# Layer 0's attention heads and its mixture of experts joined into one block

**Trace summary.** How to read it: one execution, slowest core, us unless ns; L and a number is a source line. 1 busy time by engine, 2 the same in 40 slices (tenths; PEclk the granted TensorE clock), 3 DMA queues, 4 the chain that set the end, 5 groups by cost and what they waited for, 6 DMA issues and landing times. The chain is left out here.

```text
span 453.6 us, 6290 instructions; the slowest of 8 cores (444.0 to 453.6 us)
## 1 busy us (share of the span) xinstructions
PE 360.3 (79%) x1950; PEld 262.9 (58%) x1950; DVE 277.0 (61%) x583; ACT 222.4 (49%) x553; POOL 224.7 (50%) x253
## 2 busy tenths in 40 slices
PE   5655786998987978699969697786777988886796
PEld 3533454564564645477748485565655756564596
DVE  3731784568568565204989898676843586877232
ACT  3532345657565556416371716466542655555430
POOL 1524650686966971043959593140303788684000
PEclk9885896998989888989989999986956996989899
DMA  7230111105000000052363605016000000000000
GB/s 196 77 116 1 47 38 33 39 21 130 37 13 4 12 14 13 1 184 97 118 207 90 216 3 181 0 63 217 13 2 0 1 14 14 14 14 0 1 2 23
DMA packets 14721, 25.71 MB, mean 57 GB/s; under 512 B 2640, under 2 KB 8152, under 8 KB 14560
## 3 DMA queue, kind: packets, MB, share of 16 engines
q1 hardware_dynamic: 12672, 23.24, 16.5%
q10 hardware_dynamic: 2016, 2.07, 1.6%
HBM read 25.02 MB, written 0.28 MB: 56 GB/s over the span
## 5 line engine op out<-in xcount | busy, mean ns | idle before, releaser
L291 POOL TENSOR_SCALAR all_lut_leaf<-all_lut_bit,all_lut_steps,all_lut_table 128x288 f32<-128x288 int32 x128 | 82.6, 659 | 28.6 <-DVE all_lut_bits L282 23.6
L870 ACT ACTIVATE hd_probs<-hd_s_ps,hd_negmax 128x128 f32<-128x128 f32 (+2 forms) x96 | 51.7, 542 | 61.9 <-DVE hd_negmax L935 61.5
L935 DVE TENSOR_REDUCE hd_negmax<-hd_s_ps 128x1 f32<-128x128 f32 (+2 forms) x96 | 46.1, 504 | 35.4 <-PE hd_s_ps L792 17.6
L305 DVE COPY_PREDICATED all_lut_leaf<-all_lut_bits,all_lut_leaf 128x1152 f32<-128x1152 uint8 (+2 forms) x48 | 56.9, 1186 | 5.1 <-POOL all_lut_leaf L291 4.4
L800 PE MATMUL hd_t_ps<-all_identity,hd_probs 128*128 128x128 f32 x256 | 42.8, 293 | 19.8 <-ACT hd_probsT L877 18.3
L800 PEld LDWEIGHTS hd_t_ps<-all_identity,hd_probs 128*128 128x128 f32 x256 | 30.1, 148 | 38.0 <-issue 25.9
L877 ACT ACTIVATE hd_probsT<-hd_t_ps 128x128 f32<-128x128 f32 (+1 forms) x64 | 26.2, 442 | 31.2 <-PE hd_t_ps L800 31.1
L788 PE MATMUL hd_s_ps<-at0i_KE,hd_QE 128*128 128x128 f32 (+3 forms) x64 | 31.1, 605 | 10.6 <-POOL at0i_KO L1002 10.6
L997 POOL TENSOR_TENSOR hd_RS<-hd_RS,at0i_sin 128x512 f32<-128x512 f32 x16 | 20.4, 1272 | 38.5 <-DVE hd_RS L930 37.9
L324 POOL TENSOR_TENSOR all_lut_weights_lo<-all_lut_leaf,all_lut_weights_hi 128x288 fp32r<-128x288 f32 x16 | 13.3, 829 | 49.6 <-ACT all_lut_weights_hi L316 49.6
L929 DVE TENSOR_TENSOR all_gate<-hd_fold_ps,at0i_cos 128x512 f32<-128x512 f32 x16 | 11.0, 690 | 31.4 <-PE hd_fold_ps L78 31.4
(11 more groups left out here) (310 smaller groups left out, 1021.3 us busy)
## 6 DMA issues: line engine op xcount, KB each, us to landing
weights_to_fold<-in_fold SPq DMA_DIRECT2D x8, 640.0 KB, 4.3
at0i_stage_fold<-in_fold SPq DMA_DIRECT2D x8, 448.0 KB, 3.5
at_moe_raw_up<-in_w_up SPq DMA_DIRECT2D x8, 256.0 KB, 3.3
at_moe_raw_gate<-in_w_gate SPq DMA_DIRECT2D x8, 256.0 KB, 4.4
at_moe_raw_down<-in_w_down SPq DMA_DIRECT2D x8, 256.0 KB, 2.9
all_lut_index<-in_index ACTq DMA_DIRECT2D x14, 144.0 KB, 2.2
at0i_stage_plain<-in_plain SPq DMA_DIRECT2D x8, 192.0 KB, 3.1
moe_prob_b<-probs SPq DMA_DIRECT2D x1, 1024.0 KB, 5.1
```

The costliest lines, as they stand in the source:

```text
L291: nc.gpsimd.tensor_scalar(g["leaf"][:, i, :], g["bit0"][:], g["steps"][:, i:i + 1], g["table"][:, 2 * i:2 * i + 1], ALU.mult, ALU.add).the ...
L305: nc.vector.copy_predicated(at[:, :, 0, :], mask, at[:, :, gap, :]).then_inc(lut.level_done, 1)
L870: nc.scalar.activation(PR[:, h % BACK, starts[i]:starts[i + 1], :], score(h, i).rearrange("p (j n) -> p j n", j=SEES[i]), ACT.Exp, bias=NM ...
L935: nc.vector.tensor_reduce(NM[:, h % BACK, i:i + 1], score(h, i), AX.X, ALU.max, negate=True).then_inc(s.max_done, 1)
```

**Timings so far.**

| | before |
|---|---|
| time, median of 3 runs | 455.42 us (454.52 to 455.48) |
| the profiled execution | 455.41 us |
| its span, slowest core (core 1) | 453.6 us (the cores: 444.0 to 453.6) |
| mean granted TensorE clock, core 1 | 0.887 of full speed (the cores: 0.887 to 0.912) |
| busy, share of core 1's span | PE 79%, DVE 61%, POOL 50%, ACT 49% |
| barrier waits of PE (L110), each once | 4.5, 3.0, 2.5, 2.2, 2.2 us |
| low part of a weight tile on POOL (L1096) | 1279 ns, mean of 8 |
| UL of an expert on DVE (L1225) | 742 ns, mean of 16, two per expert |

**Task.**

```python
def _L0_attn_ref(x, ...):                 # 16 heads, causal, head width 128 (64 + 64 with rope)
    ...
    attn = jax.nn.softmax(scores, axis=-1)
    out = jnp.einsum('bhqk,bhkd->bhqd', attn, v)
    out = out.transpose(0, 2, 1, 3).reshape(b, s, H * HD)
    return out @ Wo

def _moe_forward(x, ...):                 # 7 routed experts, top 2, and one shared expert
    ...
    probs = jax.nn.softmax(masked, axis=-1)
    u = jnp.einsum('nh,ehi->eni', xt, Wup) + bup[:, None, :]
    g = jax.nn.silu(jnp.einsum('eni,eij->enj', u, Wgate) + bgate[:, None, :]) * u
    eo = jnp.einsum('enj,ejh->enh', g, Wdown) + bdown[:, None, :]
    out = jnp.einsum('ne,enh->nh', probs, eo)
    ...                                   # the shared expert is added

x = L0_attn_x
xn = _layernorm(x, axis=-1)
s = _L0_attn_ref(xn, ...)
g = _silu(_L0_ffn_ref(xn, ...))
x = x + s * g
# layer 1: attention again, and a feed-forward part whose weights are looked up in a table of 16
```

**Patch.** The heads of layer 0 and the experts become one block. There is no clearing of semaphores and no barrier between them. The experts' tiles are placed at fixed offsets over memory of the heads' stage that is free by then, and their PSUM banks are those of the heads, so waits on the heads' semaphores guard the reuse. On TensorE the turning of the routing probabilities goes behind head 13's scores; the projection of pairs 0 to 3 goes between the transposes of heads 12 and 13; up(0) goes in two halves behind transposes of head 14, pairs 4 and 5 behind those of head 15, and pair 6 behind the last values. Then follow gating(0), the projection of pair 7, up(1), up(2), gating(1), down(0) and so on as before. ScalarE and GpSimd split the first two experts' up and gate weights during the last heads, and VectorE makes expert 0's UL and UP there. The decoding of the three chunks starts beside experts 1, 3 and 5 in place of 0, 2 and 4. The work itself is the same.

```diff
--- before.py
+++ after.py
     def __init__(self, nc, name, last=False):
-        self.nc, self.name, self.last, self.stack, self.sems = nc, name, last, ExitStack(), []
+        self.nc, self.name, self.last, self.stack, self.banks, self.sems = nc, name, last, ExitStack(), ExitStack(), []
 
     def __enter__(self):
         return self
 
     def __exit__(self, *error):
+        self.banks.close()
         self.stack.close()
         if self.sems and not self.last and not any(error):
             self.nc.clear_and_free_semaphores(self.sems)
...
     def ps(self, name, shape):
-        return self.stack.enter_context(self.nc.psum_tensor(f"{self.name}_{name}", shape, F32))
+        return self.banks.enter_context(self.nc.psum_tensor(f"{self.name}_{name}", shape, F32))
...
             st.outs, st.folded = halves(g["OUTS0"], SEQ), halves(g["FOLDED0"], D)
+            region = -(-nc.sbuf_base // 32) * 32
             with Stage(nc, "at0i") as inner:
                 latent_buffers(inner, st, 0)
 
                 g["fold"] = inner.sb("stage_fold", [P, 2, sum(FOLD[0].values())])
                 g["plain"] = inner.sb("stage_plain", [P, 2, sum(PLAIN[0].values())])
                 start(nc, a, g, lut, staged, moe, st)
-                heads(nc, a, g, lut, staged, 0, st, moe)
-            experts(nc, a, g, lut, moe, st, ahead)
+                heads(nc, a, g, lut, staged, 0, st, moe, lambda k, sem, folds: Experts(k, a, g, lut, moe, st, ahead, sem, folds, region))
...
         spread_at = lambda p: TILES * 2 * (p + 1) + p
+        if layer == 0:
+            k.banks.close()
+            rest = follow(k, s, folds)
         block = k.stack.enter_context(nc.Block())
...
         @block.sync
@@ -738,6 +742,7 @@
                 for e in range(2):
                     for n in ("up", "gate"):
                         load_expert(sp, a, moe, n, e)
+                rest.sync(nc, sp)
 
         @block.tensor
         def _(pe):
@@ -839,16 +844,34 @@
                 if ahead and layer == 0:
                     keys(p + 1)
                 scores(h, TILES - 1)
+                if layer == 0 and h == HEADS - 3:
+                    rest.tensor_probs(nc, pe)
                 if h >= 2:
                     for i in range(TILES // 2, TILES):
                         turn(h - 2, i)
+                        if layer == 0 and h >= HEADS - 2:
+                            rest.tensor_project(nc, pe, 2 * (h - HEADS + 2) + i - TILES // 2)
             spread(PAIRS - 2)
             values(PAIRS - 2)
-            for h in (HEADS - 2, HEADS - 1):
-                for i in range(TILES):
-                    turn(h, i)
-            spread(PAIRS - 1)
-            values(PAIRS - 1)
+            if layer == 0:
+                for m in range(DC):
+                    for i in range(TILES // 2):
+                        turn(HEADS - 2, m * TILES // 2 + i)
+                    rest.tensor_up(nc, pe, 0, m)
+                for m in range(DC):
+                    for i in range(TILES // 2):
+                        turn(HEADS - 1, m * TILES // 2 + i)
+                    rest.tensor_project(nc, pe, PAIRS - 4 + m)
+                spread(PAIRS - 1)
+                values(PAIRS - 1)
+                rest.tensor_project(nc, pe, PAIRS - 2)
+                rest.tensor(nc, pe)
+            else:
+                for h in (HEADS - 2, HEADS - 1):
+                    for i in range(TILES):
+                        turn(h, i)
+                spread(PAIRS - 1)
+                values(PAIRS - 1)
 
         @block.scalar
         def _(act):
@@ -896,6 +919,8 @@
                 exps(h, TILES - 2)
                 if e == 1 and folds and p + 2 < PAIRS:
                     fold(p + 2)
+                if layer == 0 and h == HEADS - 2:
+                    rest.scalar_weights(nc, act, 0)
                 if e == 1 and p >= 2:
                     out_high(p - 2)
                 if e == 0 and p >= 2:
@@ -909,12 +934,25 @@
                 if h == 3 and layer == 0:
                     router.scalar(nc, act)
             copy_spread(PAIRS - 2)
-            for h in (HEADS - 2, HEADS - 1):
+            for i in range(TILES):
+                copy_turned(HEADS - 2, i)
+            if layer == 0:
+                rest.scalar_weights(nc, act, 1)
+                out_high(PAIRS - 2)
+                for i in range(TILES // 2):
+                    copy_turned(HEADS - 1, i)
+                rest.scalar_up_high(nc, act, 0)
+                for i in range(TILES // 2, TILES):
+                    copy_turned(HEADS - 1, i)
+                copy_spread(PAIRS - 1)
+                out_high(PAIRS - 1)
+                rest.scalar(nc, act)
+            else:
                 for i in range(TILES):
-                    copy_turned(h, i)
-            out_high(PAIRS - 2)
-            copy_spread(PAIRS - 1)
-            out_high(PAIRS - 1)
+                    copy_turned(HEADS - 1, i)
+                out_high(PAIRS - 2)
+                copy_spread(PAIRS - 1)
+                out_high(PAIRS - 1)
 
         @block.vector
         def _(dve):
@@ -979,12 +1017,20 @@
                         router.vector_logits(nc, dve)
                     if h == 5:
                         router.vector_probs(nc, dve)
+                if layer == 0 and h == HEADS - 3:
+                    rest.vector_probs(nc, dve)
                 if e == 0 and p - 1 in chunk_of:
                     lut_select(nc, dve, g, lut, chunk_of[p - 1], FIRST_LEVEL)
             invert(HEADS - 1)
-            for p in (PAIRS - 2, PAIRS - 1):
-                out_scale(p)
-                out_low(p)
+            out_scale(PAIRS - 2)
+            out_low(PAIRS - 2)
+            if layer == 0:
+                rest.vector_up_low(nc, dve, 0)
+                rest.vector_scale(nc, dve, 0)
+            out_scale(PAIRS - 1)
+            out_low(PAIRS - 1)
+            if layer == 0:
+                rest.vector(nc, dve)
 
         @block.gpsimd
         def _(pool):
@@ -1010,270 +1056,341 @@
                     lut_low(nc, pool, g, lut, chunk_of[p - 1])
                 if p in chunk_of:
                     lut_leaves(nc, pool, g, lut, chunk_of[p])
+            if layer == 0:
+                rest.gpsimd(nc, pool)
+
+def project_pair(nc, st, o_ps, m, p):
+
+    cols = slice(m * P, (m + 1) * P)
+    return matmul3(nc, o_ps, st.folded.hi[:, p, cols], st.folded.lo[:, p, cols], st.outs.hi[:, p, :], st.outs.lo[:, p, :],
+                   p == 0, p == PAIRS - 1)
 
 
 def project(nc, st, o_ps, m):
 
-    cols = slice(m * P, (m + 1) * P)
     for p in range(PAIRS):
-        mm = matmul3(nc, o_ps, st.folded.hi[:, p, cols], st.folded.lo[:, p, cols], st.outs.hi[:, p, :], st.outs.lo[:, p, :],
-                     p == 0, p == PAIRS - 1)
+        mm = project_pair(nc, st, o_ps, m, p)
     return mm
...
+class Experts:
...
+    def __init__(self, k, a, g, lut, moe, st, ahead, heads, folds, region):
+        nc = k.nc
+        self.a, self.g, self.lut, self.moe, self.st, self.ahead, self.heads, self.folds = a, g, lut, moe, st, ahead, heads, folds
+        place = lambda name, shape, at, dt=F32: nc.alloc_sbuf_tensor_at(f"moe_{name}", shape, dt, offset=region + at)
+
...
+        self.UH, self.UL = place("UH", [P, 2, DC, SEQ], 35840, F32R), place("UL", [P, 2, DC, SEQ], 44032, F32R)
+        self.G = place("G", [P, DC, SEQ], 52224)
+        self.hi["down"], self.lo["down"] = place("hi_down", weights, 56320, F32R), place("lo_down", weights, 60416, F32R)
+        self.GH, self.GL = place("GH", [P, 2, DC, SEQ], 64512, F32R), place("GL", [P, 2, DC, SEQ], 72704, F32R)
...
+        self.ups, self.gate_ps = [k.ps("up_ps0", [P, DC, SEQ])], k.ps("gate_ps", [P, DC, SEQ])
+        self.ups.append(k.ps("up_ps1", [P, DC, SEQ]))
+        self.down_ps = self.attended_ps = k.ps("down_ps", [P, DC, SEQ])
+        self.turn_ps = self.down_ps[0:EXPERTS, 0, :]
+        self.att = g["BESIDE"][:, 0:DC * SEQ].rearrange("p (c n) -> p c n", c=DC)
...
+    def sync(self, nc, sp):
+        a, g, moe, s, heads = self.a, self.g, self.moe, self.s, self.heads
+        sp.wait_ge(self.folds.sem.wvo_ready, PAIRS - 2)
+        sp.wait_ge(self.folds.sem.plain_lo_done, PAIRS - 2)
+        sp.dma_start(self.b_up[:], a["b_up"]).then_inc(s.small_loaded, 16)
+        sp.dma_start(self.b_gate[:], a["b_gate"]).then_inc(s.small_loaded, 16)
+        sp.dma_start(self.b_down[:], a["b_down"]).then_inc(s.small_loaded, 16)
+        sp.wait_ge(s.turn_copied, 1)
+        sp.dma_start(self.prob_dram, self.probT[:]).then_inc(s.prob_stored, 16)
+
+        def load(n, e):
+            if e < EXPERTS:
+                sp.wait_ge(self.w_lo[n], e - 1)
+                load_expert(sp, a, moe, n, e)
+
+        load("up", 2)
+        load("gate", 2)
+        sp.wait_ge(s.prob_stored, 16)
+        sp.wait_ge(heads.s_ready, self.SCORED)
...
+    def tensor_probs(self, nc, pe):
+        pe.wait_ge(self.heads.rp_read, self.ROPED)
+        for t in range(QT):
```

(164 more changed lines are left out.)

326 lines of the change are left out of this document (102 added, 224 removed).

**Estimate beforehand.** TensorE was taken to set the pace around the change, with VectorE and TensorE nearly full in the experts' phase. Barrier, clock and filled gaps made 7.7 us, less a 2.6 us bubble: 5.1 us saved, 450.3 us, range 446.0 to 454.5 us.

**Outcome.** Run time went down by 3.2%.

| | before | after |
|---|---|---|
| time, median | 455.45 us (454.52 to 455.55, 4 runs) | 440.68 us (439.78 to 441.99, 4 runs) |
| ratio after to before, 95% interval | | 0.9677 [0.9652, 0.9702] |
| span of the profiled execution, slowest core | 453.6 us (core 1) | 438.0 us (core 2) |
| mean granted clock, all cores | 0.887 to 0.912 | 0.898 to 0.913 |

What follows compares the result with a forecast made beforehand.

Steps and rivals of the forecast that it cites:

- filled gaps: Heads' tail on TensorE: matmuls moved there fill idle time, 1.9 us and 1.0 us saved.
- bubble of 2.6 us: TensorE behind gating(0): new idle time while ScalarE and GpSimd take some 6.7 us and TensorE has about 4.1 us of matmuls.
- The barrier's 3.0 us: Between heads and experts: TensorE's wait at the barrier goes, 3.0 us saved.
- The clock's 1.8 us: Projection behind the barrier, 11.0 us at granted clock 0.84: without the stop, most of 1.8 us saved.
- The table load of 1.28 us: ScalarE behind gating(0): first link of the chain of some 6.7 us that was to open the bubble.
- The way to the other side: Experts' phase: decoded chunks one expert later each delay down products 2 to 3 us, giving 457 us; slower had chance 0.08.

**Why the prediction was wrong.**

The direction was right, and filled gaps and the missing barrier gave something each. The size was wrong by a factor of nearly three: 5.1 us were forecast, 14.8 us came. The main cause of the measured outcome is that VectorE sets the pace of the experts' phase, and that the change takes away time in which VectorE stood, in two ways: its wait while TensorE projected, 14.4 us long, and its three waits behind the decoded chunks, 5.7 us in all (core 0). UH and UL, below, are the high and the low part of an expert's up product; ScalarE makes UH, and VectorE needs it for UL. The decoded chunks belong to layer 1's looked-up weights: VectorE selects a chunk, and ScalarE then makes its high part.

A row of kernels, each with one part more, divides the gain. The ratios are those of the slowest core and carry its luck; the median core and two stretches of TensorE's timeline (from the late heads to the first gating on cores at full clock, and from there to the last down product on the median core) say what a typical core gained:

| part | by the ratios | median core | the two stretches |
|---|---|---|---|
| decoding beside experts 1, 3, 5 | 0.8 us | 2.0 us | 1.1 us |
| barrier away | 3.0 us | 0.4 us | 0.6 us |
| projection and first expert among the last heads' steps | 6.9 us | 7.1 us | 5.0 us |
| high part of a chunk one expert's step later | 4.0 us | 4.0 us | 4.9 us |
| sum | 14.7 us | 13.5 us | 11.6 us |

By the intervals of the ratios, the four steps of the first column are known to 1.2, 1.7, 2.8 and 2.8 us.

**The step that failed first: the sum was kept on TensorE.** The prediction said that VectorE and TensorE were both nearly full in the experts' phase, and then added up only TensorE's gaps. It gave the placement 2.9 us of filled gaps less a new bubble of 2.6 us, so 0.3 us net. Measured, placement brought 5 to 7 us. VectorE's account tells why. On core 0 before, from the end of the last head output's low part to the last expert's last low part, VectorE needed 96.1 us; after, it needed 75.4 us. The heads' own end came 9.3 us later, counted from the first scores, as TensorE had more to do there. That leaves 11.4 us. The 20.7 us are made of these: some 16 us of standing until the first expert's UL (14.4 us of them while TensorE projected) became 4.4 us of short waits; 2.8 us of work on expert 0 and 0.7 us for the turned probabilities moved ahead into time in which VectorE had stood; and 5.7 us of waits behind the selections went, which belong to the moved high part.

The matmuls that stayed behind the first gating, 18 more than before, were not hidden: with the chunk's high part at the same place, the phase grew by 3.9 us (79.2 to 83.1) with the early place and by 4.0 us (74.2 to 78.2) with the late one, about their 4.1 us. And TensorE's own gaps in the heads' tail gave less than the prediction took for them: on cores at full clock it stood 6.3 us there besides the barrier before, and 4.5 us after, so 1.8 us and not 2.9.

That VectorE sets the pace rests on two runs together: with the decoding moved alone, four cores lost 3.9 us more to the granted clock in this phase than the other four, and the phase took 79.0 to 79.2 us on all eight; and taking away VectorE's three waits, with its work unchanged, shortened it by 4.8 us. No run changed VectorE's own work. The placement was tried as a whole, too: what the matmuls, the splitting of weights and the first expert's UL each gave by being moved is not shown.

**The step that was missing: the moved high part of the decoded chunks.** The prediction has no term for it. Before, ScalarE did the high part of a chunk ahead of the next expert's UH, and stood up to 7.7 us for VectorE's selection. The Trainium skill's page "PSUM — Partial Sum Buffer", section "Engine vs sequencer instructions", calls the queues of ScalarE and VectorE strict FIFO; the trace agrees, as UH, next in ScalarE's program, waited with that part and started 0.76 us after it did. VectorE then waited 1.8 to 2.1 us for UH, three times. The change does the high part one expert's step later. With that order alone put back, the changed kernel took 445.6 us, and the phase from the first gating to the last down product took 83.1 us in place of 78.2. With it alone put into the kernel that still had its barrier and had only the decoding moved, the same phase fell from 79.0 to 74.2 us on every core, and the time from 454.8 to 449.2 us. The prediction read the decoding's position in the diff ("beside experts 1, 3 and 5") and not where its high part stands on ScalarE. In both kernels GpSimd's low part of the chunk moved along with it; what it is worth by itself was not tried.

**The barrier's 3.0 us: not a saving by itself on a typical core.** The wait was there, 3.04 us on every core. Taking the barrier away without placing anything brought 3.0 us by the ratios, known to 1.7 us, but 0.4 us on the median core and 0.6 us in the two stretches. TensorE then waited 2.3 us for the copy of the turned probabilities, which stands behind the last heads' steps on VectorE. Putting a barrier into the finished kernel cost 2.6 us by the ratios, 0.9 us on the median core, and 1.5 us of the stretch to the first gating. The prediction took a wait that goes for time that is gained, and counted it in full.

**The clock's 1.8 us: read from one core.** The prediction took the granted clock of 0.84 behind the barrier for a result of the idle stretch. On core 1 it was the lower level, 0.50, from some 1.2 us after TensorE went on, for some 3.4 us. On the seven other cores the granted clock was 1.00 behind the same 3.04 us of barrier. Core 0, from 190 to 205 us (PE busy 14.93 of 15.00 us, the granted clock 1.00):

```profile
190.00:205.00 15.00, 14.93 (x66) 11.91 (x65) 2.34 (x4) 4.24 (x7) 4.44 (x5) 1.00 0.39 142
```

In the part from the late heads to the first gating, six of eight cores before lost nothing to the clock and two some 5 us; after, four lost nothing and four 1.7 us. The Trainium skill's "TensorE: Matmul & The Clock Gate", section "HAM oscillation — how this bites in real kernels", tells of kernels that fall back to half rate at recurring gaps; here one gap at the same place of the same program was followed by half rate on one core of eight only.

**The bubble of 2.6 us: too long a chain.** It was to open behind the first gating, while ScalarE and GpSimd prepare the weights of up(2). TensorE stood 0.9 us there. The table load of 1.28 us, which the prediction put into the chain, ran while gating(0) was still at work, so it cost nothing; the copy of the projection (1.01 us) and the weights' split (0.62 us) came as expected.

**The way to the other side did not happen.** The decoded chunks, one expert later, were to hold up each down product by 2 to 3 us. With the decoding moved alone, the phase fell by 1.2 us.

What stays open: the two stretches give 11.6 us on cores at full clock (39.6 + 78.2 us against 49.2 + 80.2 us), the median core's span 13.5 us and the slowest core's time 14.7 us. How often a core falls to a low clock varies between cores and runs of one kernel by more than these differences, and whether the change made it rarer was not settled.

**What to carry to other kernels.**

Where two engines are nearly full in a phase, keep the sum on each of them: list what each stands for, from the end of the phase before to the end of this one, and see which account yields the phase's length. A wait that goes is a gain only where nothing else ends just behind it. In a reordered diff look at each in-order engine for an instruction that waits on a slow producer with a needed one behind it; moving such an instruction back by one step of the pipeline gave 4.8 us of 79 here, as one of the smallest edits. And before a granted clock is put into a sum, read the same stretch on all cores.

**What the runs showed of the hardware.**

The clock was granted at a level that is neither full nor half. In the kernel without barrier and placement, core 1, TensorE was busy without a gap from 206 us on, at full clock; from 210 us the granted clock was 0.81, with 0.50 in between, and full again from 226 us. One-microsecond stretches; the columns are length, busy us (instructions) of PE, weight loads, DVE, ACT and POOL, granted clock, DMA share and GB/s:

```profile
209.00:210.00 1.00, 1.00 (x6) 0.81 (x5) 0.62 (x2) 1.00 (x3) 0.00 (x0) 1.00 1.18 362
210.00:211.00 1.00, 1.00 (x5) 0.83 (x4) 0.96 (x3) 1.00 (x3) 0.55 (x1) 0.88 0.82 298
211.00:212.00 1.00, 1.00 (x5) 0.83 (x4) 1.00 (x2) 1.00 (x3) 0.82 (x1) 0.81 0.98 375
...
219.00:220.00 1.00, 1.00 (x4) 0.72 (x3) 1.00 (x3) 0.12 (x1) 1.00 (x3) 0.50 0.00 0
...
226.00:227.00 1.00, 1.00 (x6) 0.80 (x5) 1.00 (x1) 0.00 (x0) 0.95 (x1) 1.00 0.00 0
```

With it the 512-column matmuls followed one another every 0.26 us in place of every 0.23. The Trainium skill's "TensorE: Matmul & The Clock Gate", section "Seeing it yourself", describes such a state, 13/16 of the clock, as a peak-current limit that takes the whole die when its cores run dense matmuls together. The granted 0.81 agrees, and so does that kernel, in which all eight cores showed it, for 4 to 16 us. The kernel with the decoding moved does not: there cores 0, 1, 4 and 5 fell to 0.81 at about 213 us, and cores 2, 3, 6 and 7, two of each die, stayed at 1.00 from 202 to 236 us. Where VectorE sets the pace, as in that phase, it cost no time: in the kernel without barrier and placement the phase took 78.5 to 79.6 us on all eight cores, though the mean granted clock in it lay between 0.86 and 0.94.
